# Attention scores from 50 operand rows a head, two heads in the two row halves of TensorE

**Profile.** The page is one execution under the profiler, slowest core; times in us unless marked ns, Lnnn a source line. Parts: engine busy times, 40 slices in busy tenths (PEclk is TensorE's granted clock), DMA queues, the critical chain, the costliest instruction groups (busy, mean ns, idle before and its releaser), DMA issues.

```text
span 609.2 us, 8481 instructions; the slowest of 8 cores (594.4 to 609.2 us)
## 1 busy us (share of the span) xinstructions
PE 543.8 (89%) x2880; PEld 375.7 (62%) x2880; DVE 443.6 (73%) x1245; ACT 261.2 (43%) x593; POOL 175.9 (29%) x222
## 2 busy tenths in 40 slices
PE   1799899999787699979969799898999889999997
PEld 0578688888564356545535455554554668878885
DVE  4588897986879668757747677576782578888765
ACT  4330353323242367646646466475677631212100
POOL 3013444271874522112111121202122412301101
PEclk9989899999886889989979899899999999999999
DMA  7711006059588900804708043160220030200010
GB/s 213 157 36 55 15 18 190 19 155 178 168 173 215 166 3 0 140 20 84 137 8 141 20 103 56 33 120 11 62 103 19 6 119 5 69 2 34 2 43 27
DMA packets 26940, 47.60 MB, mean 78 GB/s; under 512 B 3144, under 2 KB 19376, under 8 KB 25360
## 3 DMA queue, kind: packets, MB, share of 16 engines
q1 hardware_dynamic: 26896, 47.05, 33.0%
HBM read 29.77 MB, written 16.91 MB: 77 GB/s over the span
## 4 chain that ended last, share of the span: by engine, by line
PE 61%; DMA 17%; DVE 7%; SPq 5%; issue 4%; POOL 3%; ACT 3%; POOLq 0%; DVEq 0%; ACTq 0%
PE ps_upper L476 18%; DMA Qop<-mT 14%; PE ps_lower L476 13%; PE ps_upper L1264 10%; PE ps_upper L1280 7%; PE ps_lower L1247 7%; DVE ps_lower L1144 2%; ACT W L1208 2%; SPq L1037 2%; DMA Vraw<-v 2%; SPq L335 1%; PE ps_lower L464 1%; PE ps_lower L1356 1%; PE ps_upper L464 1%; DMA v<-V 1%
## 5 line engine op out<-in xcount | busy, mean ns | idle before, releaser
L1144 DVE CUSTOM_DVE_ANT_0 ps_lower<-ps_lower,mask 128x256 f32<-128x256 f32 (+7 forms) x256 | 188.4, 783 | 78.7 <-PE ps_lower L1247 76.5
L1208 ACT ACTIVATE W<-ps_upper 128x512 f32<-128x512 f32 (+3 forms) x384 | 164.0, 497 | 99.5 <-PE ps_upper L1264 97.4
L1264 PE MATMUL ps_upper<-Qop,Kop 128*128 128x512 f32 (+2 forms) x384 | 127.3, 395 | 22.5 <-DMA Qop<-mT 21.9
L1247 PE MATMUL ps_lower<-Kop,Qop 126*128 126x512 f32 (+2 forms) x384 | 120.2, 391 | 8.1 <-DVE mx L1144 7.0
L1264 PEld LDWEIGHTS ps_upper<-Qop,Kop 128*128 128x128 f32 x384 | 70.0, 198 | 83.9 <-ACT W L1208 47.7
L1125 POOL TENSOR_SCALAR_AFFINE_SELECT W<-W 128x512 f32<-128x512 f32 x64 | 40.6, 635 | 215.2 <-ACT W L1208 215.2
L476 PE MATMUL ps_lower<-We,xTa 128*128 128x512 f32 x384 | 96.6, 408 | 0.0
L1247 PEld LDWEIGHTS ps_lower<-Kop,Qop 126*128 126x128 f32 x384 | 72.5, 206 | 36.9 <-DVE mx L1144 23.6
L476 PE MATMUL ps_upper<-We,xTc 128*128 128x512 f32 x384 | 92.8, 398 | 0.0
L1280 PE MATMUL ps_upper<-W,V 128*32 128x512 f32 (+3 forms) x768 | 82.8, 513 | 2.3 <-POOL W L1125 2.2
L476 PEld LDWEIGHTS ps_lower<-We,xTa 128*128 128x128 f32 x384 | 73.9, 195 | 17.2
(11 more groups left out here) (138 smaller groups left out, 558.8 us busy)
## 6 DMA issues: line engine op xcount, KB each, us to landing
Qop<-q_split SPq DMA_DIRECT2D x16, 512.0 KB, 7.3
q_split<-part SPq DMA_DIRECT2D x16, 256.0 KB, 3.1
k_split<-part SPq DMA_DIRECT2D x16, 256.0 KB, 3.6
Kop<-k_split SPq DMA_DIRECT2D x8, 512.0 KB, 11.2
Kop<-k_split SPq DMA_DIRECT2D x16, 256.0 KB, 13.1
o_sums<-O SPq DMA_DIRECT2D x32, 68.0 KB
Xa<-in_L_attn_x_dram SPq DMA_DIRECT2D x4, 512.0 KB, 4.3
rawE<-in_L_ffn_We_dram SPq DMA_DIRECT2D x8, 256.0 KB, 6.0
```

Source lines behind the costliest of these rows:

```text
L1144: dve.tensor_tensor_reduce(tile, tile, m.mask[:, S - w:S], 1.0, LOWEST, ALU.add, ALU.max, m.mx[:, item:item + 1]).then_inc(s.maxed, 1)
L1208: act.activation(m.W[r % SLOTS][:, h, c0:512], s.psS[(r * HG + h) % 3][:, c0:512], ACT.Exp, scale=float(DK) ** -0.5).then_inc(s.exps, 1)
L1247: ins = pe.matmul(s.psM[:, to:to + cols], m.Q[n][0:MAX_ROWS, item // HALF, h, qt % 4 * P:(qt % 4 + 1) * P], m.K[n][0:MAX_ROWS, h, c:c + co ...
L1264: pe.matmul(s.psS[row % 3][:, c:512], K[:, h, kt * P:(kt + 1) * P], Q[:, j, h, c:512], start=True, stop=True).then_inc(s.scores, 1)
```

**Starting point.**

| | before |
|---|---|
| median of three runs | 611.48 us |
| profiled execution, slowest core | span 609.2 us |
| PE busy | 543.8 us (89%) |
| DVE busy | 443.6 us (73%) |
| ACT busy | 261.2 us (43%) |
| POOL busy | 175.9 us (29%) |
| chain that ended last | PE 61%, DMA 17% (Qop<-mT 14%), DVE 7%, SPq 5% |
| operand loads, page part 6 | Qop 16 x 512 KB, Kop 8 x 512 KB and 16 x 256 KB |
| granted TensorE clock, 320 to 360 us | 0.91 |
| granted TensorE clock, 400 to 480 us | 1.00 |

**Task.**

```python
x = x + 0.5 * ffn(layernorm(x), Wg, We, be)          # top 2 of 8 experts
x = x + attn(layernorm(x), Wq, bq, Wk, bk, Wv, bv, Wo, bo, positions)
x = x + 0.5 * ffn(layernorm(x), Wg, We, be)

# attn: x is [16, 1024, 256], 16 heads of 16, rotary positions on Q and K
scores = jnp.einsum('bhqd,bhkd->bhqk', Q, K) * scale
scores = jnp.where(causal, scores, NEG_INF)
weights = jax.nn.softmax(scores, axis=-1)
attn = jnp.einsum('bhqk,bhkd->bhqd', weights, V)
```

**Change tried.** The low-by-low product is dropped, so a head needs 48 operand rows for the maxima and 50 for the exponentials. Even heads of a group take partitions 0 to 49, odd heads 64 to 113, so an operand buffer is half as wide in the free dimension, and there are six instead of three. The order of steps 0 to 6 is computed: the matmuls of the maxima are spread evenly over the scores, and each score takes a head of the other half than the maximum matmul ahead of it. Group 1's operands are loaded with group 0's, the others three steps ahead.

```diff
-QK_ROWS = 4 * DK
-MAX_ROWS = P - 2
-BUFFERS = 3
+PAIR = P // 2
+QK_ROWS = 3 * DK
+SCORE_ROWS = QK_ROWS + 2
+PAIRS = HG // 2
+BUFFERS = 6
...
-ITEMS = [*range(HALF), "turn0", *range(HALF, MT), "turn1"]
+def max_items():
+    halves = [[(j, qt, head) for qt in range(QT) for head in range(HG)] for j in range(2)]
+    return [*halves[0], "turn0", *halves[1], "turn1"]
...
+    if g + 1 == ALL_GROUPS:
+        return front_order(plan)
+    done = FILL if g == 0 else len(ITEMS) - CARRY
+    items = [(0, i) for i in ITEMS[done:]] + [(1, i) for i in ITEMS[:len(ITEMS) - CARRY]]
+    pieces = [(back, item, c) for back, item in items for c in range(chunks(item))]
+    scores, order, sent = len(plan) * HG, [], 0
+    for r in range(len(plan)):
+        heads = list(range(HG))
+        for place in range(HG):
+            due = (r * HG + place + 1) * len(pieces) // scores
+            member = None
+            while sent < due:
+                back, item, c = pieces[sent]
+                order.append(("max", back, (item, c)))
+                member = None if turned_half(item) is not None else tile_place(item)[0] % 2
+                sent += 1
+            head = next((h for h in heads if h % 2 != member), heads[0])
+            heads.remove(head)
+            order.append(("score", r, (head, place)))
+            if place == 1:
+                order.append(("weigh", (r - LAG) % len(plan), 0))
+                if r in (LAG - 1, LAG + 3):
+                    order.append(("sums", 1, 1) if r == LAG - 1 else ("sums", 0, 0))
...
         def operands(arena):
-            m.Q.append(arena.take(f"Qop{len(m.Q)}", [P, 2, HG, S // 2], FR))
-            m.K.append(arena.take(f"Kop{len(m.K)}", [P, HG, S], FR))
+            for _ in range(2):
+                m.Q.append(arena.take(f"Qop{len(m.Q)}", [P, 2, PAIRS, S // 2], FR))
+                m.K.append(arena.take(f"Kop{len(m.K)}", [P, PAIRS, S], FR))
...
     def sp_load_qk(self, sp, g):
...
+        sp.wait_ge(s.rows_set[n], 1)
+        if g >= BUFFERS:
+            sp.wait_ge(s.exps, (g - BUFFERS + 1) * s.R * HG)
+        for member in range(2):
+            heads, at = slice(hg * HG + member, (hg + 1) * HG, 2), member * PAIR
...
+            for dst, src in ((m.Q[n][at:at + 2 * DK], both_q), (m.Q[n][at + 2 * DK:at + 3 * DK], q[0]),
+                             (m.K[n][at:at + DK], k[0]), (m.K[n][at + DK:at + 3 * DK], both_k)):
+                sp.dma_start(dst.bitcast(F32), src).then_inc(s.qk_loaded[n], 16)
...
     def sp_load_maxima(self, sp, g, j):
...
-        for part in range(2):
+        for member in range(2):
+            for part in range(2):
+                at, of = member * PAIR + QK_ROWS + part, part * HALF + member * HALF // 2
+                row = m.Q[g % BUFFERS][at:at + 1, j].bitcast(F32)
...
     def sp_step_b(self, sp, g):
...
         self.sp_load_maxima(sp, g, 1)
-        if 0 < g < ALL_GROUPS - 2:
-            sp.wait_ge(s.exps, (g * s.R) * HG)
-            self.sp_load_qk(sp, g + 2)
+        if g + 3 < ALL_GROUPS:
+            self.sp_load_qk(sp, g + 3)
...
     def pool_rows(self, pool, own, n):
-        own.done(pool.memset(self.mem.Q[n][QK_ROWS:P].bitcast(F32), 0.0))
-        pool.memset(self.mem.K[n][QK_ROWS:P].bitcast(F32), 1.0).then_inc(self.b.rows_set[n], 1)
+        for at in (PAIR // 2, PAIR + PAIR // 2):
+            own.done(pool.memset(self.mem.Q[n][at:at + PAIR // 2].bitcast(F32), 0.0))
+            own.done(pool.memset(self.mem.K[n][at:at + PAIR // 2].bitcast(F32), 1.0))
...
     def pe_max(self, pe, g, item, chunk=None):
...
+        w, at = (qt + 1) * P, h % 2 * PAIR
+        for piece in range(chunks(item)):
+            if chunk in (None, piece):
...
+                ins = pe.matmul(s.psM[:, to:to + cols],
+                                m.Q[n][at:at + QK_ROWS, item[0], h // 2, qt % QT * P:(qt % QT + 1) * P],
+                                m.K[n][at:at + QK_ROWS, h // 2, c:c + cols], start=True, stop=True)
...
     def pe_score(self, pe, g, r, h):
...
-        pe.matmul(s.psS[row % 3][:, c:512], K[:, h, kt * P:(kt + 1) * P],
-                  Q[:, j, h, c:512], start=True, stop=True).then_inc(s.scores, 1)
+        pe.matmul(s.psS[row % 3][:, c:512], K[at:at + SCORE_ROWS, head // 2, kt * P:(kt + 1) * P],
+                  Q[at:at + SCORE_ROWS, j, head // 2, c:512], start=True, stop=True).then_inc(s.scores, 1)
...
     # program, SyncE
-            sp.wait_ge(a.ln2.xn_ready, 2 * UNITS - 2)
-            sp.wait_ge(a.x1_stored[0], 16 * UNITS // 2)
-            self.sp_load_qk(sp, 1)
...
+            self.sp_load_qk(sp, 2)
             self.sp_wait_projected(sp, UNITS - 1)
-            self.sp_load_qk(sp, 2)
```

More of the change, by code:

```diff
@@ L102, with tile_place, max_column, max_count @@
 HALF = MT // 2
-ITEMS = [*range(HALF), "turn0", *range(HALF, MT), "turn1"]
+QT = KT // 2
+def max_items():
+    halves = [[(j, qt, head) for qt in range(QT) for head in range(HG)] for j in range(2)]
+    return [*halves[0], "turn0", *halves[1], "turn1"]
+ITEMS = max_items()
 CARRY = 5
 FILL = 25
-def tile_place(t):
-    j, t = divmod(t, HALF)
-    return t // (KT // 2), j * (KT // 2) + t % (KT // 2)
+def tile_place(item):
+    j, qt, head = item
+    return head, j * QT + qt
+def max_column(item):
+    j, qt, head = item
+    return j * HALF + (head % 2 * PAIRS + head // 2) * QT + qt
+def max_count(item):
+    return [i for i in ITEMS if turned_half(i) is None].index(item) + 1
 def turned_half(item):
     return {"turn0": 0, "turn1": 1}.get(item)
+def chunks(item):
+    return 1 if turned_half(item) is not None or tile_place(item)[1] < QT else 2
 def max_ring():
@@ L123, in max_ring @@
     for item in ITEMS:
-        size = 1 if turned_half(item) is None and tile_place(item)[1] < KT // 2 else 2
+        size = 1 if turned_half(item) is None and chunks(item) == 1 else 2
         ring[item] = (pos, size)
@@ L133, in score_plan, with front_order @@
     return [(j, kt, max(0, kt - 4 * j) * P, kt >= 4 * j) for j in range(2) for kt in range(4 * j + 4)]
[L139 to L142, removed]
 LAST = ("sswsmswosmmsssmswsssmwwsssssssssw"
         "ossswsswsssssswsswssssssswsssssssw")
[L147 to L152, removed]
+def front_order(plan):
+    done = len(ITEMS) - CARRY
+    work = {"s": [("score", r, (h, h)) for r in range(len(plan)) for h in range(HG)],
@@ L153, in step_order @@
             "w": [("weigh", (r - LAG) % len(plan), 0) for r in range(len(plan))],
             "o": [("sums", 1, 1), ("sums", 0, 0)],
-            "m": [("max", 0, item) for item in ITEMS[done:]] + [("max", 1, item) for item in ITEMS[:ahead]]}
-    order = [work[kind].pop(0) for kind in (FIRST if g == 0 else STEADY if g + 1 < ALL_GROUPS else LAST)]
+            "m": [("max", 0, (item, None)) for item in ITEMS[done:]]}
+    order = [work[kind].pop(0) for kind in LAST]
     assert not any(work.values())
+    return order
@@ new lines, in step_order @@
+def step_order(plan, g):
+    if g + 1 == ALL_GROUPS:
[21 more added lines that the diff above has]
+                    order.append(("sums", 1, 1) if r == LAG - 1 else ("sums", 0, 0))
+    assert sent == len(pieces)
@@ L677, in sp_step_a @@
         if u == 2:
-            sp.wait_ge(self.b.rows_set[0], 1)
             self.sp_load_qk(sp, 0)
+            self.sp_load_qk(sp, 1)
         if exists(u):
@@ L1018, in sp_load_qk @@
         n = g % BUFFERS
[L1019 to L1026, removed]
+        sp.wait_ge(s.rows_set[n], 1)
[3 more added lines that the diff above has]
+            heads, at = slice(hg * HG + member, (hg + 1) * HG, 2), member * PAIR
+            q, k = self.qs[b, :, :, :, heads, :], self.ks[b, :, :, heads, :]
+            both_q, both_k = q.rearrange("t d j h n -> (t d) j h n"), k.rearrange("t d h n -> (t d) h n")
+            for dst, src in ((m.Q[n][at:at + 2 * DK], both_q), (m.Q[n][at + 2 * DK:at + 3 * DK], q[0]),
+                             (m.K[n][at:at + DK], k[0]), (m.K[n][at + DK:at + 3 * DK], both_k)):
+                sp.dma_start(dst.bitcast(F32), src).then_inc(s.qk_loaded[n], 16)
+    QK_LOADS = 16 * 8
     def sp_load_v(self, sp, b):
@@ L1034, in sp_load_maxima @@
         sp.wait_ge(s.m_out, 2 * g + j + 1)
-        for part in range(2):
[L1036 to L1040, removed]
+        for member in range(2):
+            for part in range(2):
+                at, of = member * PAIR + QK_ROWS + part, part * HALF + member * HALF // 2
+                row = m.Q[g % BUFFERS][at:at + 1, j].bitcast(F32)
+                sp.dma_start(row.rearrange("p h (t n) -> p (h t) n", n=P),
+                             m.mT[j][of:of + HALF // 2, :].bitcast(F32)).then_inc(s.m_loaded[j], 16)
+    M_LOADS = 16 * 4
     def sp_store_sums(self, sp, g):
@@ L1064, in pool_rows @@
     def pool_rows(self, pool, own, n):
-        own.done(pool.memset(self.mem.Q[n][QK_ROWS:P].bitcast(F32), 0.0))
-        pool.memset(self.mem.K[n][QK_ROWS:P].bitcast(F32), 1.0).then_inc(self.b.rows_set[n], 1)
+        for at in (PAIR // 2, PAIR + PAIR // 2):
```

(65 more changed lines are left out.)

**Effect.** Change in run time: +17.5%.

The changed kernel took 719.21 us (median of five runs, 717.36 to 735.03) against 611.84 us before: a ratio of 1.175 (95% interval 1.170 to 1.179), 107 us slower where 25 us less was forecast. Some executions of any kernel here are slower by some per cent, with a lower clock on the cores of one die: the ratios with an interval leave them out, while the medians and ranges are of all runs.

The account below looks back on a forecast made before the run. It took the late copy of negated maxima to end each 34.8 us attention step, with VectorE wanting 28 us. 611.5 - 17 (five steps) - 5 (first and sixth) - 2 (earlier group 1 fetch, more fills) = 587 us, range 572 to 604.

Parts of the forecast that it names:

- VectorE (28 us) and ScalarE (20.5 us) bound a step: Attention step's compute: VectorE about 28 us for row maxima with accumulator reads, ScalarE 20.5 us for exponentials, both under 34.8 us.
- 31 to 32: Forecast length in us of one attention step after the change, against 34.8 us before.
- the copy of the maxima ended each step: Next group's negated maxima, copied into Qop, land 15.02 us after issue and open the next step; forecast about 30 us in.
- 17 us and more: Five attention steps gain about 3.5 us each, 17 us; the first and the sixth gain 2 to 3 us each.
- the evenly spread order only helps: Second half's transpose comes at about a fifth of a step; with the smaller load, load and store start 2 to 3 us earlier.
- neighbouring matmuls of the two halves may overlap: Attention steps: matmuls in the two row halves may overlap, saving TensorE's waits on ScalarE and VectorE rather than bounds; no size.
- twice as many row fills on GpSimd take a little: Twice as many setting fills on GpSimd cost a little, beside a little gained at phase A's end from fetching group 1 earlier.
- about 214 us: Where the prediction had the eight attention steps begin; it had them end at 485 us.
- The way to no gain that was named: Eight shorter-run load transfers, four maxima copies and the 27 GB/s tail keep steps at 34 us or more: 613 us; within 0.5%: 0.06.

**Why the prediction was wrong.**

The main cause of the 107 us is TensorE's clock. Score and maxima matmuls that read 48 or 50 of the array's 128 rows ran at 1.2 GHz here all or most of the time, where those that read 126 or 128 rows mostly got 2.4. Shown from both sides. With nothing changed in the old kernel but the rows read (products and maxima are then left out of the scores), it took 759.0 us against 616.07, at a granted clock of 0.50 from 260 to 440 us on all eight cores, with TensorE busy 100% of that time. With all rows read again in the changed kernel (which then adds up the scores of two heads) it took 653.07 us instead of 719.21, and the slowest core's clock in that stretch was 0.98 instead of 0.52. That the kernel was slowed by the clock, and not the other way round, is seen in the busy time: in the old kernel with few rows TensorE was never idle there, at 0.50. The clock isn't all of it: with it back, 40 us over the old kernel remain (653.07 against 612.76), of which the new order alone, in the old layout, costs 18; the rest wasn't isolated.

Point by point:

- That VectorE (28 us) and ScalarE (20.5 us) bound a step, with TensorE's waits as a mere saving: this is the step that failed. The sum had no term for TensorE's own work. The profile before shows how much it was: TensorE was busy 160.58 of 180.00 us, which by my estimate is 31 us of a step of 34.8, more than VectorE's 28. And the clock was taken to stay, while every TensorE duration read from the old profile holds for the clock that it was granted there. At about half of it TensorE became the bound: with the halves and buffers but the old order it was busy 179.24 of 180.00 us, and that kernel took 686.85 us. In the changed kernel, with the new order, it was busy 157.77 of 180.00 us and waited besides for VectorE's results. A step took 49.1 us, not 31 to 32.
- That the copy of the maxima ended each step, and that 17 us and more would come from it: the wait did go, from 21.9 to 4.4 us. But the lighter loads weren't needed for that. The new order alone, with loads of 2.0 MB, had it at 4.1 us. And at the low clock the copy is in time anyway: in the old kernel with few rows, with its loads and order as they were, no matmul waited for it.
- That the evenly spread order only helps: it costs. Alone, at full clock, it took 634.2 us against 616.07, although it won 17.8 us of waiting for copies: TensorE's waits for VectorE's maxima and their negation rose from 10.5 to 39.7 us. In the changed kernel, putting the transposes two maxima matmuls later only moved most of that wait, and the kernel took 720.89 us. The place where it shows isn't its cause, which stays open.
- That neighbouring matmuls of the two halves may overlap: right. In the changed kernel they start within 0.01 us of each other. Going from 50 rows in one half to two halves in six buffers took the kernel, in the old order, from 759.0 to 686.85 us. Of these 72 us a part is clock again: in the 180 us from 260 us on TensorE did 823 matmuls instead of 652, 26% more, while its mean clock was 0.57 instead of 0.50, 14% more. What the overlap, the buffers and the loads gave each wasn't tried apart. Together it is less than the 143 us that reading few rows costs.
- That twice as many row fills on GpSimd take a little: the first step waited 7.2 us for GpSimd instead of 2.2, and the start of the attention didn't come earlier (first score at 197.5 against 193.7 us). The steps themselves begin there, and not at about 214 us; no term of the sum hangs on that.
- The way to no gain that was named (a tail of the load, 613 us) wasn't the one that came. The tail was still there, but TensorE waited only 4.4 us for the copies behind it.

The parts don't add up simply. Going over to few rows +143, to the halves and buffers -72, to the new order +32 (719.2 - 686.9) lead from the old kernel to the new by way of the runs between, and so must add up to the whole; they aren't prices that hold elsewhere. At full clock the order is +18.

The Trainium skill's page "TensorE: Matmul & The Clock Gate", section "What's actually happening", says that the clock is throttled by default and released by how busy the array has recently been. The trace agrees on a lower level of 1.2 GHz and a full one of 2.4, but busy time as the profile counts it doesn't tell the two apart here: TensorE busy 100% stayed at 1.2 GHz, and busy 87% (155.72 of 180.00 us) with all rows it got 0.98. The measurement decides. The same page, section "Part 3: Packing small matmuls — row/col tiling", says that matmuls in distinct row groups run at once; the pairs that start together agree.

**What to carry to other kernels.**

Before making matmuls narrower in rows, ask what the clock will do: rows of zeros that seem wasted may be what keeps TensorE at 2.4 GHz, so try the row count alone in the old kernel first, a small edit that here gave 759 us. When a forecast shortens a step, check it against the busy time of the fullest engine too, here TensorE's: about 31 us of 34.8. When a profile's clock row changes, reread every TensorE duration before using it in a sum. An order of work should be tried apart from the layout it was made for; here it removed one wait and put back two.

**What the hardware showed that wasn't expected.**

- The same instructions, in columns and count, with 126 and 128, 64, or 48 and 50 rows: granted clock 0.93, 0.50 and 0.50 from 260 to 440 us on the slowest core (0.89 to 0.96 on the eight cores with all rows, 0.50 on each with few). Counts between 64 and 126 weren't tried, nor 48 rows in only one of the two kinds of matmul.
- Rows 64 to 125 of the old operands are zeros times ones. They add nothing to the scores, and without them and the maxima rows the kernel took 754.79 us instead of 612.76.
- With 48 and 50 rows in both row halves the clock wasn't pinned. From 260 to 440 us the changed kernel's cores had means of 0.50 to 0.67, and those with the higher clock did more: 819 matmuls at 0.67, 717 at 0.50. Why it rises on one core and not on another is open.
- Two matmuls in the two row halves start 0.01 us apart and take 0.79 and 0.69 us (512 and 384 columns) side by side, at 1.2 GHz.
